# Graph layer with eight experts: weight splitting moved into the last edge pass, fewer products for router and output bias

**Trace summary.** How to read it: one execution, slowest core, us unless ns; L and a number is a source line. 1 busy time by engine, 2 the same in 40 slices (tenths; PEclk the granted TensorE clock), 3 DMA queues, 4 the chain that set the end, 5 groups by cost and what they waited for, 6 DMA issues and landing times.

```text
span 3493.6 us, 72193 instructions
## 1 busy us (share of the span) xinstructions
PE 3174.9 (91%) x17312; PEld 2474.6 (71%) x17312; DVE 2786.1 (80%) x5697; ACT 1685.1 (48%) x4460; POOL 1634.2 (47%) x1816
## 2 busy tenths in 40 slices
PE   4998999999999999999998488888779999999999
PEld 3776666666666666666666355555579999999998
DVE  6775888888888988888889899999756666666665
ACT  1222334343344433333434355555457767777776
POOL 2222777777677777777776277777400000000000
PEclk9998899999999999999999699999889999999999
DMA  7345999999999999999998477777500000000000
GB/s 183 117 118 152 255 256 264 262 263 262 255 253 266 263 267 256 262 263 247 261 255 224 137 229 229 225 229 229 156 7 13 12 18 12 13 16 12 17 12 9
DMA packets 521309, 592.11 MB, mean 169 GB/s; under 512 B 188085, under 2 KB 397252, under 8 KB 520976
## 3 DMA queue, kind: packets, MB, share of 16 engines
q1 hardware_dynamic: 310618, 347.52, 34.2%
q0 software_dynamic: 202016, 232.77, 25.4%
q10 hardware_dynamic: 8473, 9.56, 0.9%
HBM read 425.31 MB, written 163.37 MB: 169 GB/s over the span
## 4 chain that ended last, share of the span: by engine, by line
PE 55%; DVE 14%; DMA 9%; issue 9%; SPq 5%; DVEq 3%; POOL 2%; ACT 1%; another core or an unknown queue 1%; ACTq 0%; POOLq 0%
PE psum L712 10%; PE psum L714 10%; PE psum L713 10%; PE psum L930 8%; PE psum L774 4%; PE psum L790 4%; DMA ve_d<-weights 3%; DVE weights L1460 2%; DVE part L1474 2%; PE psum L854 2%; DMA weights<-kv_tab,idx 2%; DVEq L1654 2%; DMA region_r<-kv_tab,idx 2%; POOL weights L642 2%; DVE region_s L1651 1%
## 5 line engine op out<-in xcount | busy, mean ns | idle before, releaser
L642 POOL DMA_INDIRECT weights<-kv_tab,idx x450 | 552.5, 1228 | 250.6 <-issue 162.8
L790 PE MATMUL psum<-region_x,weights 125*125 x1800 | 492.0, 396 | 68.4 <-issue 40.5
L1213 ACT ACTIVATE region_s<-psum,bns 128x250 f32<-128x250 f32 x800 | 402.9, 554 | 285.8 <-PE psum L714 285.8
L774 PE MATMUL psum<-we,weights 64*125 64x256 f32 x1800 | 524.8, 411 | 0.0
L1704 DVE TENSOR_TENSOR parts_h<-region_s,parts_h 128x500 fp32r<-128x500 f32 x400 | 269.8, 679 | 310.6 <-ACT parts_h L1217 283.2
L930 PE MATMUL psum<-region_s 125*125 125x264 f32 x1800 | 451.3, 400 | 70.9 <-DVE region_s L1651 70.9
L1093 ACT ACTIVATE weights<-psum,region_s 125x250 f32<-125x250 f32 x450 | 211.3, 469 | 594.9 <-PE psum L782 317.3
L930 PEld LDWEIGHTS psum<-region_s 125*125 125x125 f32 x1800 | 304.0, 187 | 218.1 <-DVE region_x L1640 69.4
L790 PEld LDWEIGHTS psum<-region_x,weights 125*125 125x125 f32 x1800 | 325.6, 192 | 170.5 <-issue 129.6
L774 PEld LDWEIGHTS psum<-we,weights 64*125 64x125 f32 x1800 | 299.7, 187 | 182.9 <-issue 154.4
L642 POOL DMA_INDIRECT kv_more<-kv_tab,idx x300 | 369.3, 1231 | 110.8 <-issue 83.2
(11 more groups left out here) (249 smaller groups left out, 7485.9 us busy)
## 6 DMA issues: line engine op xcount, KB each, us to landing
region_s<-ve_d SPq DMA_DIRECT2D x450, 256.0 KB, 3.0
ve_d<-weights SPq DMA_DIRECT2D x225, 256.0 KB
ve_d<-kv_more SPq DMA_DIRECT2D x150, 256.0 KB
weights<-in_attr_t SPq DMA_DIRECT2D x450, 62.5 KB
ve_d<-region_r SPq DMA_DIRECT2D x75, 256.0 KB
kv_tab<-region_s SPq DMA_DIRECT2D x50, 224.0 KB
region_s<-ab_d SPq DMA_DIRECT2D x450, 1.0 KB
weights<-kv_tab,idx POOLq DMA_INDIRECT x450
```

Source lines behind the costliest of these rows:

```text
L642: nc.gpsimd.indirect_dma_start(kg[r][0:T, w, :], None, kv_tab, bass.IndirectOffsetOnAxis(idx[:, r, w:w + 1], 0)).then_inc(gathered[r], 16)
L774: last = mm(psum[0:T, s % 2, w * D:(w + 1) * D], att_b[:, s % RP, w * T:(w + 1) * T], we[:, :], start=True, stop=True)
L790: last = mm(psum[0:T, 2 + s % 2, w * D:(w + 1) * D], hott[:, s % RA, w * T:(w + 1) * T], q_all[:, bass.ds(j, 1), :].rearrange("p o d -> p ...
L1213: last = fn(fh[:, layer, o, :], psum[:, bk + e % 2, o * BN:(o + 1) * BN], ACT.Relu, bias=bns[:, layer, 1, col:col + 1], scale=bns[:, layer ...
```

**Old kernel.**

| what | value |
|---|---|
| time, median of three runs | 3479.37 us (3468.14 to 3493.67) |
| profiled execution, own time | 3496.55 us |
| profiled execution, span | 3493.6 us |
| busy share of the span | PE 91%, DVE 80%, ACT 48%, POOL 47% |
| edge pass, 2400 to 2500 us, busy us of 100 | PE 87.33, DVE 91.02, ACT 59.34, POOL 71.83 |
| edge pass, from one L1648 to the second after it (two rounds) | 2485.85 to 2499.67 us |
| last `acc` addition of the edge pass (L1640) begins | 2508.10 us |
| ScalarE in the expert stage, mean of one | L1213 554 ns, L1217 610 ns; L1204 (one weight piece) 612 ns median |
| VectorE in the expert stage, one lower weight piece (L1696) | 686 ns |

**Reference program.**

```python
feat = jnp.mean(x, axis=0)                       # x has a leading axis of length 1
w = jax.nn.softmax(feat @ Wr + br, axis=-1)      # router, 8 experts
h = jax.nn.relu(_bn(jnp.einsum('bfd,edh->bfeh', x, W1) + b1, g1, be1, m1, v1))
h = jax.nn.relu(_bn(jnp.einsum('bfeh,ehk->bfek', h, W2) + b2, g2, be2, m2, v2))
y = jnp.einsum('bfeh,ehd->bfed', h, Wo) + bo
return jnp.einsum('bfed,fe->bfd', y, w)
```

**Patch.**

- The first eight weight pieces (`EARLY`) are split in eight rounds of the edge pass, which are written out of the loops of ScalarE and GpSimd: ScalarE makes an upper part at the end of a round, GpSimd the lower part. Of the other 16 pieces, split in block 0, VectorE makes the ten lower parts of the first two layers and GpSimd the six of the third layer.
- The first residual is loaded in the edge pass, into a place that is free there; the second right after it.
- The router's upper and lower weights lie side by side, so a block's router takes 8 products instead of 12, and VectorE adds the two halves.
- The output bias product takes fp32r operands, with upper part, lower part and rest of the product stacked on 24 rows, instead of fp32 operands with 8 rows; VectorE makes three columns groups of gates for it.

```diff
+EARLY = 8
+SPLIT = 20
+KB = 24
...
+        fgn = fxn = carve(13 * 2 * BN, 2, D, parts=T)
...
+        fres = [carve(None, 2, D, parts=T)]
+        assert used[0] <= 8200 + RP * E2 // 2
+        fres.append(carve(None, 2, D, parts=T))
...
+            d_body(0)
+            sp.wait_ge(m_stored, 16 * NB)
             load_res(0, 0)
+            with sp.Fori(1, SI) as it:
+                d_body(it)
+
+
+            sp.wait_ge(acc_done, STEPS)
             load_res(1, 1)
...
+            def lower_weights(n):
+
+                e, i = n // 3, n % 3
+                pool.wait_ge(f_wh, 2 + n + 1)
+                nc.gpsimd.tensor_tensor(wxl(i, e).rearrange("p c n -> p (c n)"), wx[i][:, e].rearrange("p c n -> p (c n)"),
+                                        wxh(i, e).rearrange("p c n -> p (c n)").bitcast(F32), ALU.subtract).then_inc(f_wp, 1)
+
             d_body(0)
-            with pool.Fori(1, SI) as it:
+            with pool.Fori(1, SPLIT) as it:
                 d_body(it)
...
+            for n in range(EARLY):
+                d_body(SPLIT + n)
+                lower_weights(n)
+            with pool.Fori(SPLIT + EARLY, SI) as it:
+                d_body(it)
+            for n in range(EARLY, 3 * NX):
+                if n % 3 == 2:
+                    lower_weights(n)
...
                 for t in range(2):
-                    for c in range(2):
-                        last = mm3(psum[0:T, 7, t * NX:(t + 1) * NX], [x[:, u, c, t * T:(t + 1) * T] for x in (fxh, fxl)],
-                                   [wr_h[:, c, :], wr_l[:, c, :]], c == 0, c == 1)
+                    both, upper = psum[0:T, 7, t * 2 * NX:(t + 1) * 2 * NX], psum[0:T, 7, t * 2 * NX:t * 2 * NX + NX]
+                    xh, xl = [[x[:, u, c, t * T:(t + 1) * T] for c in range(2)] for x in (fxh, fxl)]
+                    mm(both, xh[0], wr_p[:, 0, :], start=True, stop=False)
+                    mm(upper, xl[0], wr_p[:, 0, 0:NX], start=False, stop=False)
+                    mm(upper, xl[1], wr_p[:, 1, 0:NX], start=False, stop=False)
+                    last = mm(both, xh[1], wr_p[:, 1, :], start=False, stop=True)
                 last.then_inc(f_lg, 1)
...
                 for t in range(2):
-                    last = mm(psum[0:T, 7, t * D:(t + 1) * D], fwt[:, u, t * T:(t + 1) * T], bo_e[:, :], start=True, stop=True)
+                    last = mm(psum[0:T, 7, t * D:(t + 1) * D], fwt[0:KB, u, t * T:(t + 1) * T], bo_p[0:KB, :], start=True, stop=True)
                 last.then_inc(f_bo_done, 1)
...
             d_body(0)
-            with act.Fori(1, SI) as it:
+            with act.Fori(1, SPLIT - 1) as it:
+                d_body(it)
...
+            for n in range(EARLY):
+                d_body(SPLIT - 1 + n)
+                upper_weights(n)
+            with act.Fori(SPLIT - 1 + EARLY, SI) as it:
                 d_body(it)
...
+                    if isinstance(b, int) and b == 0:
+                        for n in range(max(EARLY, 3 * (e + 2)), min(3 * (e + 3), 3 * NX)):
+                            upper_weights(n)
...
-                signal(tt(fw[:, u], logits[u], mx.broadcast_to((T, 2, NX)), ALU.mult), f_w, b + 1)
+                wait(dve, f_wt, b)
+                order(tt(gw[0:T, :, 0:NX], logits[u], mx.broadcast_to((T, 2, NX)), ALU.mult))
+                tt(gw[0:T, :, 2 * NX:KB], logits[u], mx.broadcast_to((T, 2, NX)), ALU.mult)
+                order(tt(fw[:, u], logits[u], mx.broadcast_to((T, 2, NX)), ALU.mult))
+                signal(tt(gw[0:T, :, NX:2 * NX], fw[:, u], gw[0:T, :, 0:NX].bitcast(F32), ALU.subtract), f_w, b + 1)
...
-                    if isinstance(b, int) and b == 0 and e >= 1:
-                        lower_weights(e)
+                    if isinstance(b, int) and b == 0 and EARLY // 3 <= e < NX - 1:
+                        lower_weights(e + 1)
...
             residual(0, 0)
             rsqrt(var, LN_EPS, root, scratch)
             residual_norm(0, 0)
-            dve.wait_ge(f_wh, 1)
-            tt(wr_l[:, :, :], wr[:, :, :], wr_h[:, :, :].bitcast(F32), ALU.subtract).then_inc(f_wl, 1)
-            lower_weights(0)
             lower_x(0, 0)
```

More of the change, by code:

```diff
@@ L133, in build @@
         wx_up = sb("wx_up", [128, 12288], F32R)
-        sb("rows_tail", [128, ET * (RW + 2) + ROWS - 12288])
+        bo_p = sb("bo_p", [128, D], F32R)
+        gw = sb("gw", [128, 2, KB], F32R)
+        sb("rows_tail", [128, ET * (RW + 2) + ROWS - 12288 - D - 2 * KB])
         parts_x = sb("parts_x", [128, 2, 2, 2, BN], F32R)
         parts_h = sb("parts_h", [128, 4, 2, 2, BN], F32R)
-        sb("region_s_tail", [128, 11240 - 12 * 2 * BN])
+        fwt = sb("fwt", [128, 2, BN], F32R)
+        sb("region_s_tail", [128, 11240 - 13 * 2 * BN])
         rec = region_r[0:T, 0:ET * RW].rearrange("p (e m) -> p e m", m=RW)
@@ L156, in build @@
         wr = sb("wr", [128, 2, NX])
-        wr_h, wr_l = sb("wr_h", [128, 2, NX], F32R), sb("wr_l", [128, 2, NX], F32R)
-        bo_e = sb("bo_e", [NX, D])
+        wr_p = sb("wr_p", [128, 2, 2 * NX], F32R)
+        bo_e = sb("bo_e", [KB, D + 2])
         ends = sb("ends", [128, 8])
@@ L183, in build, with wxh, wxl @@
         assert 3 * 4096 <= ET * (RW + 2) + R_BR
-        wxh, wxl = ([w[:, 4096 * i:4096 * (i + 1)].rearrange("p (e c n) -> p e c n", e=NX, c=2) for i in range(3)]
-                    for w in (wx_up, wx_low))
+        assert ET * RW <= 8192 and 24 * 512 <= ET * (RW + 2) + R_BR - D - 2 * KB
+        def wxh(i, e):
+            n = e * 3 + i
+            at = 512 * (n + 16 if n < EARLY else n - EARLY)
+            return wx_up[:, at:at + 512].rearrange("p (c n) -> p c n", c=2)
+        def wxl(i, e):
+            at = 4096 * i + 512 * e
+            return wx_low[:, at:at + 512].rearrange("p (c n) -> p c n", c=2)
         used = [0]
@@ L272, in build @@
         place_in = carve(None, R, 2, parts=T)
-        assert used[0] <= 8200
-        fres = carve(12 * 2 * BN, 2, 2, D, parts=T)
-        fgn = fxn = carve(None, 2, D, parts=T)
+        d_end = used[0]
+        assert d_end <= 8200
+        fgn = fxn = carve(13 * 2 * BN, 2, D, parts=T)
         fx2 = carve(None, 2, 2, D, parts=T)
+        fw = carve(None, 2, 2, NX, parts=T)
+        assert used[0] >= d_end
+        fres = [carve(None, 2, D, parts=T)]
+        assert used[0] <= 8200 + RP * E2 // 2
+        fres.append(carve(None, 2, D, parts=T))
         fxh, fxl = (parts_x[:, i] for i in range(2))
@@ L281, in build @@
         fh1h, fh1l, fh2h, fh2l = (parts_h[:, i] for i in range(4))
-        fw = carve(None, 2, 2, NX, parts=T)
-        fwt = carve(None, 2, BN, parts=NX)
         fyb = carve(None, 2, 2, D, parts=T)
@@ L323, in build @@
             sem("ends_ready"), sem("shifted"), sem("exped"), sem("back"), sem("back_out"))
-        last_in, walk_steps, walk_ready, walk_out, walk_in = (
-            sem("last_in"), sem("walk_steps"), sem("walk_ready"), sem("walk_out"), sem("walk_in"))
+        walk_steps, walk_ready, walk_out, walk_in = sem("walk_steps"), sem("walk_ready"), sem("walk_out"), sem("walk_in")
         rec_ready = sem("rec_ready")
@@ L340, in build @@
         f_bo, f_bo_done, f_outr = sem("f_bo"), sem("f_bo_done"), sem("f_outr")
+        f_wp = sem("f_wp")
         f_wh, f_wl, f_xh, f_r1h, f_r2h = sem("f_wh"), sem("f_wl"), sem("f_xh"), sem("f_r1h"), sem("f_r2h")
@@ L550, in d_body @@
                     sp.dma_start(vg[:, s], ve_d[bass.ds(k, 1)].rearrange("o p w d -> p (o w) d")).then_inc(v_in[s], 16)
[L552 to L558, removed]
             def load_res(b, u):
@@ L562, in load_res @@
                     sp.wait_ge(f_xn, b - 1)
-                sp.dma_start(fres[:, u], res_d[bass.ds(b * BN, BN), :].rearrange("(t p) d -> p t d", p=T)).then_inc(f_in[u], 16)
+                sp.dma_start(fres[u], res_d[bass.ds(b * BN, BN), :].rearrange("(t p) d -> p t d", p=T)).then_inc(f_in[u], 16)
             def store_out(b, u):
@@ L589, in _ @@
         def _(pool):
-            pool.dma_start(wz[:, :], a["dst_last"].broadcast_to((SI, EP))).then_inc(last_in, 16)
+            pool.dma_start(wz[:, :], a["dst_last"].broadcast_to((SI, EP))).then_inc(dst_c_in, 16)
             nc.gpsimd.iota(wi[:, :], [[T, EP]], base=0, channel_multiplier=0).then_inc(walk_steps, 1)
@@ L694, in d_body @@
                 order.reset()
+            def lower_weights(n):
[3 more added lines that the diff above has]
+                                        wxh(i, e).rearrange("p c n -> p (c n)").bitcast(F32), ALU.subtract).then_inc(f_wp, 1)
             d_body(0)
-            with pool.Fori(1, SI) as it:
+            with pool.Fori(1, SPLIT) as it:
                 d_body(it)
+            pool.wait_ge(f_wh, 2)
+            nc.gpsimd.tensor_tensor(wr_p[:, :, NX:2 * NX], wr[:, :, :], wr_p[:, :, 0:NX].bitcast(F32), ALU.subtract).then_inc(f_wp, 1)
+            order(nc.gpsimd.tensor_scalar(bo_e[:, 0:D], bo_e[:, 0:D], bo_e[:, D:D + 1], None, ALU.mult))
```

(72 more changed lines are left out.)

**Estimate beforehand.** TensorE was taken to set the expert stage's time from block 1 on. From 3479 us: products -34, residual -5, block 0 -26, edge pass +7, giving 3421 us; predicted 3422 us, range 3396 to 3452.

**Effect.** The kernel now needs 1.7% less time.

The changed kernel took 3414.97 us (median of four runs, 3406.24 to 3421.57), beside 3473.76 us for the kernel before (now four runs, where the table of the time before has three); the ratio is 0.9825, with a 95% interval of 0.9803 to 0.9848. The change is 1.75% faster, some 59 us.

The account below looks back on a forecast made before the run.

Parts of the forecast that it names:

- The largest term, block 0: Block 0 with its router: about 50 us instead of 76, 26 us saved, part still at the lower clock.
- the edge pass: Eight added GpSimd subtractions of 512 columns, 2.5 to 3.8 us each, lose up to 2 us a round, 7 us in all.
- the cheaper products: Router and bias products in each block: 1.3 to 1.4 us saved together, 34 us over 25 blocks.
- with eight pieces ready: Block 0: TensorE no longer waits for weight splitting and ScalarE becomes the limit; about 50 us instead of 76.
- part of that still at the lower clock: Block 0: some of the expected 50 us still runs at TensorE's lower clock; no separate size given.
- ScalarE as the next limit: Block 0: two layers 3.4 us, three more pieces 1.8 us, some 5.3 us an expert for five experts, less for the rest.
- The router's part: Each block's router: 12 products take 1.23 us, about 0.10 us each, so four fewer save 0.4 us.
- two fp32r products should take 0.24 us: Each block's bias products: 1.12 us before, 0.24 us as two fp32r products, with a little gained at the switch.
- The first residual: The wait of 4.7 us for the first residual goes; counted as 5 us in the sum.
- VectorE's extra small operations: VectorE's added small operations on gates and logits fit beside TensorE; no cost counted.

**Why the prediction was right in the sum and wrong in a step.**

The forecast was 3422 us, 57 us less than before (its terms add up to 3421 us); measured was 59 us less, and the stages sum to 60 us. That the sum came out so close is luck: block 0 gave 7 us more than forecast, the edge pass lost 4 us less, and the cheaper products gave 9 us less. The largest term, block 0, also had the wrong cause.

**Main cause: the order of VectorE's work in block 0.** The forecast said that block 0, with its router, would fall from 76 us to about 50 us, 26 us saved, because eight weight pieces are ready beforehand, with ScalarE the next limit. Block 0, router to router, went from 73.4 us to 40.15 us, and the step "with eight pieces ready" is the one that failed. What shortened block 0 is that VectorE now makes an expert's lower weight pieces while the expert before is worked: the kernel before with nothing but this look-ahead has a block 0 of 40.7 us. The changed kernel without the look-ahead has 63.6 us, so ready pieces, with the cheaper products, are worth 9.8 us by themselves. The changed kernel without any early piece and without GpSimd's share has 39.7 us, and its time (3411.2 us) is that of the changed kernel beside it (3410.75 us). Why the order matters can be read in the timeline of the kernel before, at expert 3 of block 0:

```profile
2548.57 1.12 PE L1010 MATMUL psum<-bo_e,region_s 8*125 8x256 f32 x4
...
2548.93 0.68 DVE L1704 TENSOR_TENSOR parts_h<-region_s,parts_h 128x500 fp32r<-128x500 f32 x1 [1.01 <-ACT parts_h L1217]
2549.73 0.69 DVE L1728 TENSOR_TENSOR region_s<-psum,region_s 125x512 f32<-125x512 f32 x1
2550.46 0.88 DVE L1734 SCALAR_TENSOR_TENSOR region_s<-psum,region_s 125x256 f32<-125x256 f32 x2
2551.37 1.90 DVE L1696 TENSOR_TENSOR wx_low<-weights,wx_up 128x512 fp32r<-128x512 f32 x3
2552.21 0.35 PE L712 MATMUL psum<-parts_x,wx_up 128*128 128x250 f32 x1 [2.51 <-DVE wx_low L1696]
```

In VectorE's program the pieces of expert 3 (L1696) stand behind the lower part of an activation (L1704), the addition of the output bias (L1728) and the gate of expert 0 (L1734). All three work on what TensorE's products just ahead have made, the first by way of ScalarE, and TensorE's next product needs the first of the pieces. So TensorE had nothing left to do while VectorE worked, for 2.51 us here: the two engines took turns. One expert ahead, the same subtraction of 0.69 us is made while TensorE works the layers of the expert before. The amount was not the limit: in block 0 before, VectorE was busy 34.5 of 73.4 us and ScalarE 33.3 us, and with the look-ahead alone nearly the same work (33.5 and 32.4 us) went into 40.7 us. The forecast read the waits for the pieces as a lack of pieces and passed over the one changed index in the diff.

About 8 of the 33 us come with TensorE's clock: before, with 26 us of waits spread through the block, the granted clock averaged 0.74 and the products were busy 47.25 us; with the look-ahead alone the same products were busy 39.1 us at 0.87. The forecast counted this only as "part of that still at the lower clock".

**ScalarE as the next limit.** The forecast took 5.3 us an expert for five experts and 3.4 us or so for the rest, which is 37 us, and came to about 50 us with "part of that still at the lower clock". ScalarE's own cost was nearly right: in the changed kernel its groups of three pieces begin at 2502.42, 2507.33 and 2511.99 us, 4.9 and 4.7 us apart. But it did not become the limit: in block 0 it was busy 31.5 of 40.15 us and TensorE 37.3 us. What was too large is the rest of the term, the step from 37 us to 50 us.

**Cheaper products: 34 us forecast, 25 us measured** (23.9 us over 23 blocks, 1.0 us in the last; block 0's own share is in its 33 us). The router's part was right: 0.44 us a block, against 0.4 us. The mis-sized term is the bias products, "two fp32r products should take 0.24 us": they cost 0.63 us. Over 128 rows instead of 24 they cost the 0.24 us, so the products' few rows among neighbours of 128 rows cost 0.39 us; why they do, no run shows. Even that would not have been gained: with 128 rows a block took 35.88 us instead of 35.90 us, since TensorE then waited 0.3 us in every block for VectorE's lower part of the activations.
The Trainium skill, "TensorE: Matmul & The Clock Gate", section "Why this matters for your kernels", says of small contractions: "K=32 single mm = same time as K=128". This case does not bear it out between products of 128 rows: 0.63 us for two of 24 rows, 0.24 us for two of 128.

**The first residual: 4.7 us forecast, 4.7 us measured** (14.0 to 9.3 us from the last addition to the router).

**The edge pass: 7 us of loss forecast, 2.9 us measured.** The forecast took the loss from GpSimd's time: 2.5 to 3.8 us for a subtraction of 512 columns, scaled up from 0.95 us for a comparison of 125 columns, with 1.9 us to spare in a round. The subtraction took 1.27 us and fitted. What it cost came out of VectorE: beside six of the eight subtractions an addition of 125x512, for which TensorE waits, took 1.56 us instead of 0.68 us, as beside the one from 2124.16 to 2125.43 us:

```profile
2124.41 1.56 DVE L1706 TENSOR_TENSOR region_s<-region_s 125x512 f32<-125x512 f32 x1
```

Without any early piece the pass took 520.1 us against 521.65 us beside it, so some 1.6 us of the loss are theirs by these two traces; where the other 1.3 us come from, no run shows. With the look-ahead in place the loss bought nothing.

**VectorE's extra small operations** fit beside TensorE, as forecast: TensorE is busy for all of the 825.57 us of blocks 1 to 23.

**What to carry to other kernels.**

When a busy engine waits for a helper that is itself half idle, look first at where the helper's instruction stands in its own order, and move it one step ahead of its use; that one index was worth 33 us here, and moving the work to another stage or engine nothing on top of it. Compare the helper's busy time with the stage's length before giving its work away: it was 34 of 73 us. A GpSimd that looks idle is not free to use: what it did here partly came out of VectorE's time. And when a change bundles several ideas, undo them one at a time: a right total can hide a part that does nothing.

**What the runs showed of the hardware.**

GpSimd's elementwise work was not free for VectorE: a GpSimd subtraction of 128x512 (1.27 us) made a VectorE addition of 125x512 that began with it take 1.81 us instead of 0.69 us, and with GpSimd's share given to VectorE no addition of that line took over 0.693 us. Beside the next GpSimd piece, a VectorE subtraction of 128x500 took 1.76 us against 0.68 us.
The Trainium skill, "GPSIMD Engine Reference", section "Specifications", lists GpSimd's SBUF interfaces as shared with VectorE, with contention for VectorE instructions that have two SBUF inputs. The trace agrees: the stretched addition and the stretched subtraction have two such inputs, and the gate's pair of operations, which have one input in PSUM, took 0.87 us beside another GpSimd piece (from 2520.66 us), as without one (0.88 us).

A product of 128x250 in fp32r begins 0.117 us after the one before it at full clock, and a router product of only 8 columns 0.108 us after: fewer columns saved next to nothing, fewer products did. Before TensorE's wait of 2.79 us in the changed kernel's block 0 its products began 0.12 us apart, the upper of the two clock levels (2.4 GHz, granted clock 1.00 from 2504 to 2512 us). They still did so for a little over 1 us after the wait; then they began 0.21 us apart, as at the start of block 0, where the granted clock was 0.50, the lower level (1.2 GHz).
